# Attention chain of four layers: rotate four batches through each stage instead of two pairs, with separate step chains and buffers for preparing and finishing

### What does this kernel compute?

```python
def attn(x, ctx, wq, wk, wv, heads):      # per head: softmax(q k^T * dh**-0.5) v
    ...
def L0(x, ctx):                            # attention 0: 20 heads of 8, 256 queries, 512 keys
    return attn(x, ctx, Wq, Wk, Wv, 20) @ Wo + bo + x
def block(x, ctx):                         # L1, L3; attentions 1 and 2, then 5 and 6
    h = ln(x); x = attn(h, h, q1, k1, v1, 20) @ o1_w + o1_b + x        # 256 keys
    h = ln(x); x = attn(h, ctx, q2, k2, v2, 20) @ o2_w + o2_b + x      # 512 keys
    a, g = split(ln(x) @ ff_w1 + ff_b1)                                 # 640 + 640 columns
    return (a * gelu(g)) @ ff_w2 + ff_b2 + x
def L2(x, ctx):                            # attentions 3 (508 keys) and 4, 8 heads of 20
    enc, ca = ctx[:, :-4], ctx[:, -4:]
    hs = attn(x, enc, Wq, Wk, Wv, 8)
    ca_hs1 = attn(einsum('btc,th->bch', ca, Wq_ca)[:, indices], x, ...)   # keys and values are x
    ca_hs2 = attn(ca_hs1 @ Wq, ca @ Wk_ca, ca @ Wv_ca)                    # 4 keys
    return (hs + ca_hs2) @ Wout + b_out + x
```

### What does the change do?

- The stages become the outer loop and all four batches the inner one: batch 0, 1, 2, 3 in stage 0, then in stage 1, and so on. (stage, batch) is an instance, numbered 0 to 23.
- The background is split into `before` (what prepares an instance, placed while the instance ahead of it is computed) and `behind` (what finishes it, placed until the end of the instance after it). The steps run in three chains instead of two: two that prepare, for odd and even instances, and one that finishes all of them in turn.
- Queries (qT) and values (v20, v8) get three buffers in turn; preparing and finishing get hT and nat of their own; the transposed context is kept for all four batches. Fewer buffers remain for the probabilities (8 for 10), the biased rows (xb, 1 for 2), the natural context and qs8 (1 for 2); the small tiles of the short attention in L2 move into the feed-forward's gate tile.
- The block weights are loaded twice, not four times.
- The negated maxima go into a tile of their own (mn20, mn8), are transposed, and are added to the query operand; before they were written into the query stack, and the transpose of the whole was copied. The step that zeroed their columns (m_zero) goes.
- The copy-out of an attention (oev) waits until the outputs of the instance two ahead of it were read.
- The value product still takes two chunks at a time.

```diff
-N_P = 10
+N_P = 8
...
+def instance(u, b):
+    return B * PHASE[u] + b
...
+def ctx_keys(u, b):
+    s = []
+    for pair in range(2):
+        s += [("kv_proj", u, b, t) for t in (2 * pair, 2 * pair + 1)]
+        s += [("k_tr", u, b, pair, gg) for gg in range(3 if ATT[u]["sr"] == 32 else 2)]
+    return s
+def queries(u, b):
+    return [("q_proj", u, b)] + [("q_tr", u, b, gg) for gg in range(3 if ATT[u]["sr"] == 32 else 2)]
+def normed(tag, b):
+    return [("ln", tag, b), ("norm", tag, b), ("h_tr", tag, b)]
+def before(ph, b):
+    if ph == 0:
+        return [[("ctx_tr", b)] + ctx_keys(0, b), [("h_tr", 0, b)] + queries(0, b)]
+    if ph in (1, 4):
+        u = PHASES[ph][0]
+        return [normed(u, b) + [("qkv_proj", u, b, t) for t in range(TQ)] + [("k_tr", u, b, 0, gg) for gg in range(3)]
+                + [("q_tr", u, b, gg) for gg in range(3)]]
+    if ph == 3:
+        return [[("ca_q", b), ("q_tr", 4, b, 0)] + ctx_keys(3, b) + [("ca_kv", b), ("x_keys", b), ("k_tr", 4, b, 0, 0), ("k_tr", 4, b, 0, 1)],
+                [("h_tr", 3, b)] + queries(3, b)]
+    u = PHASES[ph][0]
+    return [normed(u, b) + queries(u, b), ctx_keys(u, b)]
+def behind(ph, b):
     def output(u):
-        return [("o_nat", u, b, i) for i in range(3)] + [("o_tr", u, b), ("o_proj", u, b)]
+        return [("x_bias", u, b)] + [("o_nat", u, b, i) for i in range(3)] + [("o_tr", u, b), ("o_proj", u, b)]
     def feed(tag):
+        first = [("ln", tag, b), ("x_bias", tag, b), ("norm", tag, b), ("h_tr", tag, b)]
         if (tag, b) == LAST_FEED:
...
+        return (first + [("ff_g", tag, b, i) for i in range(3)] + [("gelu", tag, b)]
                 + [("ff_a", tag, b, i) for i in range(3)] + [("ff_o", tag, b)])
...
     if ph == 3:
...
+        return [("x_bias", 3, b), ("o_nat", 3, b, 0), ("o_tr", 3, b), ("c_o", b), ("o_proj", 3, b)]
+    steps = output(PHASES[ph][0])
+    return steps + feed("ff1") if ph == 2 else steps + feed("ff3") + [("store", b)] if ph == 5 else steps
...
-    quads, slots, span = [], [], {}
-    for r in range(PAIRS):
-        for ph, us in enumerate(PHASES):
-            for b in (2 * r, 2 * r + 1):
...
+    quads, slots, span = [], [], []
+    for ph, us in enumerate(PHASES):
+        for b in range(B):
+            first = len(slots)
+            for u in us:
...
-    windows = [(-80, 0, background(-1, 0), None), (0, span[0, 1][0], background(-1, 1), None)]
-    for r in range(PAIRS):
-        for ph in range(len(PHASES)):
-            for b in (2 * r, 2 * r + 1):
...
-    stages = [[], []]
-    for lo, hi, parts, after in windows:
-        hi -= M_LEAD + FIRST_W + K_LEAD + 1
-        steps = [s for lists in parts for s in spread_lists(lists)]
-        for i, s in enumerate(steps):
-            put(lo - BG_LEAD + (i * max(hi - lo, 1)) / len(steps), 4, s)
-        b = parts[0][0][0][1 if parts[0][0][0][0] == "ctx_tr" else 2]
-        stages[b % 2] += [(after, lists) for lists in parts]
+    lead = M_LEAD + FIRST_W + K_LEAD + 1
+    stages = [[], [], []]
+    def spread(lo, hi, steps):
+        for i, step in enumerate(steps):
+            put(lo + i * max(hi - lo, 1) / len(steps), 4, step)
+    for k in range(len(PHASES) * B):
+        ph, b = divmod(k, B)
+        lists = before(ph, b)
+        spread(span[k - 1][0] - lead if k else -80, span[k][0] - lead, spread_lists(lists))
+        stages[k % 2].append((None, lists))
+        last = {u: [q["n"] for q in quads if q["b"] == b and q["u"] == u][-1] for u in PHASES[ph]}
+        until = span[k + 1][1] if k + 1 < len(span) else total + TAIL
+        if ph == 3:
+            spread(quads[last[4]]["slots"][-1] + PV_LAG + 1, span[k][1], last_rows(b))
+            stages[2].append((("oev", last[4]), [last_rows(b)]))
+        spread(span[k][1] + PV_LAG + 1 - BG_LEAD, until, behind(ph, b))
+        stages[2].append((("oev", last[PHASES[ph][-1]]), [behind(ph, b)]))
...
+def read_out(q):
+    if q["qd"] or q["b"] < 2 and PHASE[q["u"]] == 0:
+        return []
+    ph, b = divmod(instance(q["u"], q["b"]) - 2, B)
+    if q["u"] == 4:
+        return [("o_nat", 4, b, 0)] if ph == 3 else []
+    u = PHASES[ph][-1]
+    return [("o_nat", u, b, 0 if u == 3 else 2)]
...
+    def free(step, k):
+        if k < 0:
+            return []
+        q = last_quad[k]
+        if step[0] == "k_tr" and ATT[q["u"]]["sr"] == 32:
+            return [("max", q["n"], len(q["items"]) - 1)]
+        return [("oev", q["n"])]
     def needs(step):
+        if step[0] == "q_tr" and step[1] == 4:
+            return data_needs(step) + ([("oev", max(q["n"] for q in quads if q["u"] == 4 and q["b"] == step[2] - 2))] if step[2] >= 2 else [])
+        return data_needs(step) + (free(step, instance(4 if step[0] == "x_keys" else step[1], step[1 if step[0] == "x_keys" else 2])
+                                        - (2 if step[0] == "k_tr" else 3))
+                                   if step[0] in ("kv_proj", "qkv_proj", "x_keys", "k_tr", "q_tr") else [])
+    def data_needs(step):
...
-            return [("max", step[1], len(quads[step[1]]["items"]) - 1)]
+            return [("max", step[1], len(quads[step[1]]["items"]) - 1)] + ([("mtr", step[1] - 1)] if step[1] else [])
...
-    active, active_low = [[], []], []
+    active, active_low = [[], [], []], []
...
     while any(heads) or any(stages) or any(map(any, active)) or any(active_low):
-        for p in range(2):
+        for p in range(3):
             if not any(active[p]) and stages[p] and (stages[p][0][0] is None or stages[p][0][0] in done):
                 active[p] = [list(x) for x in stages[p].pop(0)[1]]
         best = None
-        for li in heads + active[0] + active[1] + active_low:
+        for li in heads + active[0] + active[1] + active[2] + active_low:
...
+        def three(name, shape, dt=F32):
+            return [sb(f"{name}{i}", shape, dt) for i in range(3)]
         x = [sb(f"x{b}", [P, TQ, D]) for b in range(B)]
-        ctx_n = two("ctx_n", [P, 4, C])
+        ctx_n = sb("ctx_n", [P, 4, C])
         ca_n = two("ca_n", [NCA, C])
-        xb = two("xb", [P, TQ, D])
-        nat = two("nat", [P, TQ, D])
-        natc = sb("natc", [C, D])
-        hT = two("hT", [DH, 2, SQ])
-        ctxT = two("ctxT", [C, SK])
-        caT8 = two("caT8", [C, 32])
+        xb = sb("xb", [P, TQ, D])
+        nat_in = two("nat_in", [P, TQ, D])
+        nat_out = sb("nat_out", [P, TQ, D])
+        hT_in = two("hT_in", [DH, 2, SQ])
+        hT_out = sb("hT_out", [DH, 2, SQ])
+        ctxT = [sb(f"ctxT{b}", [C, SK]) for b in range(B)]
+        caT8 = [sb(f"caT8{b}", [C, 32]) for b in range(B)]
...
-        v20 = two("v20", [P, 4, 20, 9])
-        v8 = two("v8", [P, 6, 8, 21])
+        v20 = three("v20", [P, 4, 20, 9])
+        v8 = three("v8", [P, 6, 8, 21])
         qs20 = two("qs20", [P, TQ, 20, 32], FR)
-        qs8 = two("qs8", [P, TQ + 1, 8, 64], FR)
-        qT = two("qT", [P, 5, SQ], FR)
+        qs8 = sb("qs8", [P, TQ + 1, 8, 64], FR)
+        qT = three("qT", [P, 5, SQ], FR)
...
+        mn20 = sb("mn20", [P, TQ, P], FR)
+        mn8 = sb("mn8", [P, TQ, 2, P], FR)
...
+        cT = gate[0:DH, 0, 0:2 * C].rearrange("p (i q) -> p i q", i=2)
+        cq = gate[0:DH, 1, 0:2 * C].rearrange("p (i q) -> p i q", i=2)
+        cpT = gate[0:32, 2, :]
+        cs = gate[0:C, 3, 0:32]
+        cmax = gate[0:C, 4, 0:8]
+        natc = nat_out[0:C, 0, :]
...
-        s_blk = [sem(f"block_weights{i}") for i in range(2 * PAIRS)]
+        s_blk = [sem(f"block_weights{i}") for i in range(2)]
...
+                                m = mn20[0:rows, i, :] if of(u) == 4 else mn8[0:rows, i, k, :]
+                                mm = pe.matmul(bank[:, k * a["nq"] + i * P:k * a["nq"] + i * P + rows], m, identr[0:rows, 0:rows],
+                                               start=True, stop=True)
...
+                    elif step == ("ff_o", "ff1", B - 1):
                         taken(sp, step)
-                        block_weights(2 * (step[2] // 2) + (1 if step[1] == "ff1" else 2))
+                        block_weights(1)
...
+                        for read in read_out(quads[n]):
+                            taken(act, read)
...
-                        st = query_stack(u, b)[0:rows, t0:t1, 4 * qd:4 * qd + 4, :]
-                        link(nc.vector.tensor_scalar(st[:, :, :, 3 * dh], m, -1.0, None, ALU.mult))
-                        nc.vector.scalar_tensor_tensor(out=st[:, :, :, 3 * dh + 1], in0=m, scalar=-1.0,
-                                                       in1=st[:, :, :, 3 * dh].bitcast(F32),
+                        out = mn20[0:rows, 0:t1 - t0, :] if sr == 32 else mn8[0:rows, 0:t1 - t0, :, :].rearrange("p t g m -> p t (g m)")
+                        out = out.rearrange("p t (h r) -> p t h r", r=sr)
+                        link(nc.vector.tensor_scalar(out[:, :, :, 3 * dh], m, -1.0, None, ALU.mult))
+                        nc.vector.scalar_tensor_tensor(out=out[:, :, :, 3 * dh + 1], in0=m, scalar=-1.0, in1=out[:, :, :, 3 * dh].bitcast(F32),
```

(127 more changed lines are left out.)

120 lines of the change are left out of this document (47 added, 73 removed).

### What did one profiled run look like?

How to read it: one execution, slowest core, us unless ns; L and a number is a source line. 1 busy time by engine, 2 the same in 40 slices (tenths; PEclk the granted TensorE clock), 3 DMA queues, 4 the chain that set the end, 5 groups by cost and what they waited for, 6 DMA issues and landing times.

```text
span 1135.1 us, 21190 instructions
## 1 busy us (share of the span) xinstructions
PE 1032.4 (91%) x7808; PEld 696.0 (61%) x7808; DVE 682.0 (60%) x1603; ACT 673.5 (59%) x1416; POOL 59.2 (5%) x121
## 2 busy tenths in 40 slices
PE   8999999999999989989897998998998998998977
PEld 5555565657675556657574555665767645665646
DVE  2776655885626266884744755588582716678721
ACT  5466654777654366666764656466765645567731
POOL 3000000000000000000000001000000000000000
PEclk9798976999977589999996969599998958899975
DMA  8110001110020001110112000011000200011000
GB/s 196 40 34 16 15 24 38 29 29 1 2 53 18 19 22 30 33 32 20 34 41 73 20 24 20 21 32 38 10 2 1 71 17 14 22 44 36 13 6 6
DMA packets 26028, 33.97 MB, mean 30 GB/s; under 512 B 9300, under 2 KB 17112, under 8 KB 25608
## 3 DMA queue, kind: packets, MB, share of 16 engines
q1 hardware_dynamic: 25928, 32.63, 11.8%
HBM read 10.97 MB, written 0.66 MB: 10 GB/s over the span
## 4 chain that ended last, share of the span: by engine, by line
PE 81%; DVE 7%; ACT 6%; issue 4%; DMA 1%; SPq 0%; POOLq 0%; ACTq 0%; POOL 0%; DVEq 0%
PE pv_ps L885 18%; PE mx_ps L846 14%; PE st_ps L824 11%; PE sp_ps L806 8%; PE sp_ps L807 7%; DVE mx L1275 5%; PE sp_ps L930 4%; ACT probs L1116 3%; PE sp_ps L860 3%; PE sp_ps L992 3%; PE sp_ps L912 3%; PE sp_ps L1004 3%; PE sp_ps L1043 2%; ACT oT L1123 1%; PE sp_ps L1012 1%
## 5 line engine op out<-in xcount | busy, mean ns | idle before, releaser
L1275 DVE TENSOR_REDUCE mx<-mx_ps 128x1 f32<-128x512 f32 (+2 forms) x720 | 464.6, 684 | 186.3 <-PE mx_ps L846 183.9
L1116 ACT ACTIVATE probs<-st_ps 128x512 f32<-128x512 f32 (+1 forms) x736 | 399.4, 588 | 204.3 <-PE st_ps L824 198.5
L846 PE MATMUL mx_ps<-ring,qT 64*128 64x512 f32 (+1 forms) x800 | 241.4, 450 | 21.2 <-DVE mx L1275 11.7
L824 PE MATMUL st_ps<-qT,ring 64*128 64x256 f32 x1280 | 228.2, 326 | 31.2 <-ACT probs L1116 28.2
L885 PE MATMUL pv_ps<-probs,v 128*9 128x256 f32 (+3 forms) x2944 | 212.7, 414 | 6.1 <-ACT probs L1116 5.6
L824 PEld LDWEIGHTS st_ps<-qT,ring 64*128 64x128 f32 x1280 | 163.1, 203 | 72.1 <-ACT probs L1116 37.6
L846 PEld LDWEIGHTS mx_ps<-ring,qT 64*128 64x128 f32 x800 | 117.8, 207 | 106.5 <-DVE mx L1275 56.6
L885 PEld LDWEIGHTS pv_ps<-probs,v 128*9 128x9 f32 (+2 forms) x2944 | 67.7, 96 | 82.2 <-issue 28.7
L1165 ACT ACTIVATE kdense<-sp_ps 128x512 fp32r<-128x512 f32 (+2 forms) x116 | 58.3, 543 | 31.4 <-PE sp_ps L930 31.1
L1298 DVE CAST qT<-sp_ps 128x256 fp32r<-128x256 f32 (+1 forms) x108 | 46.9, 437 | 45.2 <-PE sp_ps L860 44.9
L930 PE MATMUL sp_ps<-identr,ks 128*128 128x128 f32 (+1 forms) x416 | 70.2, 306 | 1.5 <-DVE qs L1241 1.1
(11 more groups left out here) (140 smaller groups left out, 1123.6 us busy)
## 6 DMA issues: line engine op xcount, KB each, us to landing
ring<-kdense SPq DMA_DIRECT2D x240, 64.0 KB, 2.0
wb<-in_w_blk SPq DMA_DIRECT2D x4, 1400.0 KB, 9.0
ring<-kdense SPq DMA_DIRECT2D x160, 32.0 KB, 1.8
wd<-in_w_down SPq DMA_DIRECT2D x4, 400.0 KB, 9.5
ctx_n<-in_ctx SPq DMA_DIRECT2D x4, 192.0 KB, 7.7
x<-in_x SPq DMA_DIRECT2D x4, 160.0 KB, 3.2
bias<-in_bias SPq DMA_DIRECT2D x1, 640.0 KB
out_rows<-x SPq DMA_DIRECT2D x4, 160.0 KB, 2.0
```

The lines of the kernel that those rows point to most:

```text
L824: mm = pe.matmul(st_ps[s % N_ST][0:kr, i * a["nq"]:(i + 1) * a["nq"]], key_op(n, h)[:, c * P:c * P + kr], query_rows(u, b, h), start=True, ...
L846: mm = pe.matmul(mx_ps[o % N_MX][0:rows, j * a["nk"]:(j + 1) * a["nk"]], query_rows(u, b, h)[:, tt * P:tt * P + rows], key_op(n, h)[:, 0:a ...
L1116: nc.scalar.activation(probs[0:kr, s % N_P, 0:w], st_ps[s % N_ST][0:kr, 0:w], ACT.Exp, scale=float(a["dh"]) ** -0.5).then_inc(S["probs_rea ...
L1275: nc.vector.tensor_reduce(mx[b][0:rows, t, heads[0]:heads[-1] + 1:heads[-1] - heads[0] or 1], mx_ps[(o - 1) % N_MX][0:rows, 0:a["hpm"] * a ...
```

### What were the times without the change?

| | |
|---|---|
| time, median of 3 runs | 1134.82 us (1132.3 to 1149.49) |
| the profiled execution: time, span | 1136.92 us, 1135.1 us |
| PE (TensorE matmul) busy | 1032.4 us, 91% |
| DVE busy | 682.0 us, 60% |
| ACT busy | 673.5 us, 59% |
| POOL busy | 59.2 us, 5% |
| mean granted clock of TensorE | 0.875 |
| DMA moved | 33.97 MB |
| granted clock, 40 slices, in tenths | 9798976999977589999996969599998958899975 |

### What happened to the run time?

Run time went down by 6.0%.

| | before | after |
|---|---|---|
| time, median | 1142.15 us (4 runs, 1132.3 to 1163.46) | 1067.04 us (4 runs, 1063.71 to 1087.77) |
| ratio, 95% interval | | 0.9403 (0.9356 to 0.9451) |
| span of the profiled execution | 1135.1 us | 1064.7 us |
| mean granted clock of TensorE | 0.875 | 0.904 |
| PE busy, matmuls | 1032.4 us, 7808 | 986.0 us, 7808 |

The change made the kernel 6.0% faster. Every kernel here has some executions that take one to four per cent longer at a lower clock; the ratios leave them out.

The account below looks back on a forecast made before the run. The prediction took TensorE to bound the kernel throughout, busy 1032 of 1135 us, with gains only in its idle time and low-clock stretches. Its sum was 1135 - 13 - 17 - 20 = 1085 us, between 1040 and 1128.

Parts of the forecast that it names:

- The gain of separate chains: Preparing an instance no longer waits behind finishing the same batch; 20 us off the about 96 us of TensorE idle time remaining.
- two places that it priced one by one: The window behind the pair hand-over, at clock 0.62, and batch 1's output product in 320 to 340 us, at 0.70.
- The load of block weights between the pairs: Where the first pair hands over to the second, 7.2 us of issue and the low-clock window behind go; together about 13 us.
- The feed-forwards beside a long cross attention: Three of four first feed-forwards, before two, lie beside a long cross attention, one beside the encoder stage; 17 us gained.
- Start and tail are unchanged: At the kernel's start and end, TensorE's idle time was taken to stay as it was; no gain or loss priced.
- The feared way to the other side: Single finishing chain falls behind in cross stages with feed-forward; TensorE waits some 8 us at each of eight instances, near 1149 us.

### Why was the prediction right?

The forecast was 1085 us between 1040 and 1128 and faster by over 2%; measured were 1067.04 us, ratio 0.9403 (0.9356 to 0.9451). The direction and the range held. Of its terms one came out at its size, one was right for the idle time and left out the clock, which made it some threefold too small, one rested on a reason that the runs don't bear out, and one loss was overlooked. That the sum came within 18 us of the measured time is partly luck: the overlooked loss and the gain that was put too small pulled opposite ways.

**The main cause** of the measured 6% is that finishing one batch and preparing another are separate chains and that four batches rotate, so a batch can be prepared for its next stage without waiting for the attention and the finishing just ahead. Both halves are needed. With the pairs and their four weight loads put back and the buffers and chains kept, the kernel took 1157.38 us, ratio 1.0036 to the kernel before; with the rotation kept and finishing and preparing put into one chain, 1163.34 us, ratio 1.0132; in two such joined chains that may overlap, 1164.56 us, ratio 1.0096. Only together they give 0.9403. All three still have the late start told below, worth 25 to 31 us; without it they would stand at 0.98 to 0.99 of the kernel before (an estimate), and in pairs the kernel with that start mended took 1138.65 us against 1148.63 (0.991; 0.976 by the fastest executions), while both halves with it mended give 0.9131. So each half alone may be worth one to three per cent. The new tile for the negated maxima, the fewer buffers and the copy-out's wait were in all of these kernels and bring no such gain by themselves. The place is above all the two self-attention stages (self attention is where keys come from the rows of the batch itself): 139.9 and 138.8 us for the four batches before, 106.0 and 113.3 us after. A self attention is short, and in the kernel before the chain from one stage to the next had just one of them beside it.

**The way it acts** is in good part the granted clock, in the self stages mostly. With rotation and joined chains TensorE idled 97 us and was busy 1063.1 us with its 7808 matmuls; with separate chains it idled 79 us and was busy 986.0 us with the same 7808. So 18 us were idle time and 77 us longer busy time. Span times clock, an estimate, puts 47 of these 95 us down to the clock; the ends of matmuls are modelled, and what the other busy time is stays open. In the first self stage of the kernel before the clock was 0.76 and 0.82 in the two pairs, after 1.00; with the joined chain it was 0.79 and the stage took 136.7 us, which at full clock is 108 us, as after (106.1 us). In the traces, where layer norm, transposes and projections follow each other, TensorE thins out (16 matmuls in 4 us of the kernel before), the clock falls to 0.50, and it stays there for some 30 us; two windows about as thin elsewhere were not followed by a fall, so what exactly brings it down stays open. That the clock and not the waits carries 46 of the 59 us in the self stages, and 40 of the 70 us of the whole span, is an estimate from span times clock; no run changed the clock alone.

**The gain of separate chains, put at 20 us of idle time, was mis-sized.** The forecast asked only how much of TensorE's idle time they would take away, and that part held: against the joined chains it fell by 18 us. But the forecast took nothing for what thin stretches do to the clock of the work behind them, outside of two places that it priced one by one. The span fell by 70 us although the start lost 26; less 13 and 17 us for the other two terms this leaves some 66 us for this one, and the self stages alone gave 59 us. The trace of the kernel before showed it: 158 to 190 us at clock 0.50.

**The load of block weights between the pairs, put at 13 us, came out at its size.** With that load alone left out of the kernel before, the ratio was 0.9883 (0.9774 to 0.9992), 13 us at the point and 1 to 26 us by the interval; the attention behind the hand-over took 56.8 us and not 68.7.

**The feed-forwards beside a long cross attention, put at 17 us: the size came near, the reason fell.** The forecast held that batch 1's output product runs at a clock of 0.70 beside the encoder attention and would not beside a long cross attention. The stages with and after the first feed-forward took 384.4 us before and 363.4 us after, 21 us less. But with the same rotation, and so the same place for the feed-forwards, and the chains joined they took 393.6 us. Without the separate chains the place brought nothing; no run moved the feed-forwards alone.

**"Start and tail are unchanged" was wrong for the start.** With a single buffer for the natural context, batch 1's context waits behind 1.9 MB of weights in the queue, TensorE stands 12.6 us at its transposes, and the first maximum comes at 51.0 us and not at 29.0. With that context loaded ahead of the weights into a tile still free, the kernel took 1042.2 us, ratio 0.9131 to the kernel before. So the overlooked loss was 25 us by medians and 31 us by ratios, and the gain beyond the forecast outweighed it. The tail was unchanged, 38.3 and 37.4 us.

**The feared way to the other side, a finishing chain that falls behind in the stages with feed-forward, was not seen as waits.** Those two stages did grow, by 10.5 and 13.0 us, but they now hold almost all of the feed-forward work; TensorE's waits for nat_out, the shared tile of that chain, were 5.3 us in the whole kernel (3.8 and 1.5 us), and those for gate 1.1 us.

### What carries over to other kernels?

Where the order of work is fixed at build time, ask of each preparing step which attention or finishing step it is made to stand behind, and whether its data need that; here more items in rotation paid only once preparing could start ahead of the finishing beside it. Multiply the span of each stage by its granted clock before pricing a change: a stage at 0.76 with PE shown busy over 90% has more to give than its idle time says. When a buffer goes from two to one, follow its first refill at the start of the kernel through the queue.

### What was not expected of the hardware?

- The low clock outlasts the thin stretch ahead of it. In the kernel before it fell after one window of 4 us (3.15 us busy, 16 matmuls) and stayed at 0.50 from 158 to 190 us, with PE shown busy 22.18 of 24 us in most of that time. The modelled busy share doesn't tell these stretches from those at full clock: 94.25 of 100.2 us busy at 1.00 in the cross stage. Nor does one thin window tell when it will fall: with 13 matmuls and 3.44 us busy in 688 to 692 us it stayed at 1.00.
- A kernel with a hundred waits of under 1 us each can owe more than half of a 6% gain to the clock (40 of 70 us by span times clock): TensorE's matmuls were the same 7808, and their busy time fell from 1032.4 to 986.0 us.
